# Slot tables kept on chip as one-hot products, and the first expert's weights loaded earlier, in a two-stage attention and expert kernel

### Which function is being tuned?

```python
x = x + xattn(_layernorm(x), ctx)
h = _layernorm(x)                      # then inside the second block:
h2 = h + self_attention(ln1(h))
h3 = ln2(h2).reshape(4096, 256)
logits = h3 @ wr;  probs = softmax(logits)
top1 = argmax(probs);  top2 = argmax(where(m1 > 0, -inf, logits))
loc1 = cumsum(m1, axis=0) - 1
loc2 = cumsum(m2, axis=0) - 1 + m1.sum(0)
m1 = m1 * (loc1 < C);  m2 = m2 * (loc2 < C)          # C = 1024
buf = zeros((8, C, 256))
buf = buf.at[top1, s1].set(h3, mode='drop')
buf = buf.at[top2, s2].set(h3, mode='drop')
y = 0.8 * (relu(buf @ w1 + b1) @ w2 + b2)            # by expert
moe = g1 * y[top1, s1] + g2 * y[top2, s2]
x = x + (h2 + moe)
```

### Which lines change?

The tables no longer go through HBM. A slot number is split in its low 7 bits (its partition) and its high bits (its column of 64). For each token tile and choice, two rows are built by comparing with a counting row: a one-hot row of 128 for the low part, and one of 64 for the high part that holds the token number (from 1) in place of a one. Their product on TensorE adds each token number into its place of a 128x64 table, and the table is summed over the steps on VectorE in `slot_ids`. GpSimd builds the rows of the first 15 sequences, where the scatters were (both in one place now); VectorE builds those of the last. TensorE takes the product of sequence b-1 just ahead of the ranks of sequence b. An empty place holds 0 and gets a spare row's number. The merge of first and second choices needs no transpose.

The first expert's w1 and w2 are loaded by the queue at the end of step 15, behind the shift rows; ScalarE writes the high halves at the beginning of step 16, VectorE the low halves in the middle of step 16. Their buffers are moved so that they lie over weights of the cross-attention that nothing reads any longer. The load of the second expert's weights goes behind the store of the gates.

```diff
+        NI = E * C // P
+        count_up, slot_pos, spare_id = keep("count_up", [P, P]), keep("slot_pos", [P, NI]), keep("spare_id", [P, NI])
+        slot_ids = keep("slot_ids", [P, 2, NI])
...
-        W1 = [(sc(f"W1h{k}", [P, KD, F], F32R), sc(f"W1l{k}", [P, KD, F], F32R)) for k in range(2)]
-        W2 = [(sc(f"W2h{k}", [P, FT, D], F32R), sc(f"W2l{k}", [P, FT, D], F32R)) for k in range(2)]
+        W1, W2 = [], []
+        for k in range(2):
+            W1.append((sc(f"W1h{k}", [P, KD, F], F32R), sc(f"W1l{k}", [P, KD, F], F32R)))
+            W2.append((sc(f"W2h{k}", [P, FT, D], F32R), sc(f"W2l{k}", [P, FT, D], F32R)))
...
+        def slot_rows(eng, signal):
+
+            for t in range(TT):
+                for a in range(2):
+                    eng.tensor_scalar(hot_lo[:, t, a, :], count_up[:, :], slot_at[:, 0, t, a:a + 1], None, ALU.is_equal)
+                    last = eng.tensor_scalar(hot_hi[:, t, a, :], count_up[:, 0:NI], slot_at[:, 1, t, a:a + 1],
+                                             tok_f[:, t:t + 1], ALU.is_equal, ALU.mult)
+            last.then_inc(signal, 1)
...
+        def pe_slots(pe, o):
+
+            for a in range(2):
+                for t in range(TT):
+                    last = pe.matmul(o[:, a * NI:(a + 1) * NI], hot_lo[:, t, a, :], hot_hi[:, t, a, :],
+                                     start=t == 0, stop=t == TT - 1)
+            return last
+
         def pe_ranks(pe, i):
             b = i - 3
             if not has(b):
                 return
             wait_dense(pe, "ranks", i)
+            o = dense("ranks")
+            if has(b - 1):
+                pe.wait_ge(slots_ready, b)
+                pe_slots(pe, o[:, P:P + 2 * NI])
             pe.wait_ge(masks_ready, b + 1)
             pe.wait_ge(macc_ready, b + 1)
             mm = [M[:, t, :, :].rearrange("p a e -> p (a e)") for t in range(TT)]
...
-            pe.wait_ge(ids_sel, 1)
-            pe.transpose(Dn[0][:, 0:NI], tabf[:, 0, :], ident[0:NI, 0:NI])
-            pe.transpose(Dn[0][:, NI:2 * NI], tabf[:, 1, :], ident[0:NI, 0:NI]).then_inc(idsT_full, 1)
+            pe.wait_ge(slots_ready, B)
+            pe_slots(pe, Dn[0][:, 0:2 * NI]).then_inc(slots_full, 1)
...
             def body(i):
                 xt_out(i, 0)
+                if is_late(i):
+                    weights(0, 0)
                 P3bT(i)
...
-            act.wait_ge(ids_ready, 1)
-            weights(0, 0)
             xtf(0, 0)
...
+                    if has(b - 1):
+                        dve.tensor_tensor(slot_ids[:, :, :], slot_ids[:, :, :],
+                                          dense("ranks")[:, P:P + 2 * NI].rearrange("p (a n) -> p a n", a=2), ALU.add)
                     dve.tensor_tensor(mr[:, :, :, :], dense("ranks")[:, 0:32].rearrange("p (t a e) -> p t a e", t=TT, a=2),
                                       M[:, :, :, :], ALU.mult).then_inc(dense_free[dbank["ranks"]], 1)
...
-                    if not first(b):
-                        dve.wait_ge(scattered, b * 64)
-                    link(dve.tensor_copy(tok_i[:, :], tok_f[:, :]))
-                    link(dve.tensor_scalar(tok_f[:, :], tok_f[:, :], float(S), None, ALU.add))
-                    dve.tensor_copy(slot_u[:, :, :], slot[:, :, :]).then_inc(slots_ready, 1)
+                    link(dve.tensor_copy(slot_u[:, :, :], slot[:, :, :]))
+                    dve.tensor_scalar(slot_lohi[:, 0, :, :], slot_u[:, :, :], P - 1, None, ALU.bitwise_and)
+                    link(dve.tensor_scalar(slot_lohi[:, 1, :, :], slot_u[:, :, :], 7, None, ALU.logical_shift_right))
+                    dve.tensor_copy(slot_at[:, :, :, :], slot_lohi[:, :, :, :]).then_inc(slots_split, 1)
+                    if isinstance(b, int) and b == B - 1:
+                        dve.wait_ge(slots_split, B)
+                        dve.wait_ge(tok_next, B - 1)
+                        slot_rows(dve, slots_ready)
                     link.done()
+
...
                 x_rec(i, 5)
                 y_out_T(i, 1)
                 lnx_stats(i + 2)
+                if is_late(i):
+                    weights(0, 0)
...
-            link = Chain(dve, b_link, 27, 0)
-            dve.wait_ge(ld_tab, 16)
-            dve.wait_ge(ld_tab2, 16)
-            dve.wait_ge(pool_b, 3)
+            link = Chain(dve, b_link, 25, 0)
             dve.wait_ge(cnt_full, 1)
             link(dve.tensor_copy(cnt[:, :], Dn[1][:, 0:16]))
-            link(dve.tensor_copy(tabf[:, :, :], tabs[:, :, :]))
-            link(dve.tensor_scalar(spos_i[:, :], spos_i[:, :], C - 1, None, ALU.bitwise_and))
-            link(dve.tensor_copy(spos[:, :], spos_i[:, :]))
-            link(dve.tensor_tensor(own_e[:, :], own_e[:, :], cnt[0:NI, 0:E], ALU.mult))
-            link(dve.tensor_reduce(cnt_own[:, :], own_e[:, :], AX_X, ALU.add))
-            link(dve.tensor_scalar(spos[:, :], spos[:, :], cnt_own[:, 0:1], None, ALU.is_lt))
-            link(dve.tensor_tensor(tabf[:, 0, :], tabf[:, 0, :], tabf[:, 1, :], ALU.subtract))
-            link(dve.tensor_tensor(tabf[:, 0, :], tabf[:, 0, :], spos[:, :], ALU.mult))
-            link(dve.tensor_tensor(tabf[:, 0, :], tabf[:, 0, :], tabf[:, 1, :], ALU.add))
-            dve.tensor_scalar(tabf[:, 1, :], spos[:, :], -1.0, 1.0, ALU.mult, ALU.add).then_inc(ids_sel, 1)
-            dve.wait_ge(idsT_full, 1)
-            dve.tensor_scalar(ids_all[:, :, 0], Dn[0][:, 0:NI], float(T - 1), None, ALU.min)
-            link(dve.tensor_scalar(ids_i[:, :], Dn[0][:, 0:NI], float(T - 1), None, ALU.min))
+            link(dve.tensor_tensor(first_own[:, :].rearrange("p (e c) -> p e c", e=E),
+                                   slot_pos[:, :].rearrange("p (e c) -> p e c", e=E), over(cnt[:, 0:E], E), ALU.is_lt))
+            dve.wait_ge(slots_full, 1)
+            link(dve.tensor_tensor(slot_ids[:, :, :], slot_ids[:, :, :],
+                                   Dn[0][:, 0:2 * NI].rearrange("p (a n) -> p a n", a=2), ALU.add))
+            link(dve.tensor_tensor(ids_f[:, :], slot_ids[:, 0, :], slot_ids[:, 1, :], ALU.subtract))
+            link(dve.tensor_tensor(ids_f[:, :], ids_f[:, :], first_own[:, :], ALU.mult))
+            link(dve.tensor_tensor(ids_f[:, :], ids_f[:, :], slot_ids[:, 1, :], ALU.add))
+            link(dve.scalar_tensor_tensor(ids_m[:, :], ids_f[:, :], 0.0, spare_id[:, :], ALU.is_equal, ALU.mult))
+            link(dve.scalar_tensor_tensor(ids_f[:, :], ids_f[:, :], -1.0, ids_m[:, :], ALU.add, ALU.add))
+            dve.tensor_scalar(ids_all[:, :, 0], ids_f[:, :], float(T - 1), None, ALU.min)
+            link(dve.tensor_scalar(ids_i[:, :], ids_f[:, :], float(T - 1), None, ALU.min))
             link(dve.tensor_scalar(gate_row[:, :], ids_i[:, :], P - 1, 6, ALU.bitwise_and, ALU.logical_shift_left))
             link(dve.tensor_scalar(ids_i[:, :], ids_i[:, :], 7, 1, ALU.logical_shift_right, ALU.logical_shift_left))
             link(dve.tensor_tensor(gate_at[:, :], gate_row[:, :], ids_i[:, :], ALU.add))
-            dve.tensor_copy(ids_all[:, :, 2], Dn[0][:, 0:NI])
-            dve.tensor_tensor(ids_all[:, :, 1], gate_at[:, :], Dn[0][:, NI:2 * NI], ALU.add).then_inc(ids_ready, 1)
+            link(dve.tensor_tensor(gate_at[:, :], gate_at[:, :], first_own[:, :], ALU.subtract))
+            dve.tensor_copy(ids_all[:, :, 2], ids_f[:, :])
+            dve.tensor_scalar(ids_all[:, :, 1], gate_at[:, :], 1.0, None, ALU.add).then_inc(ids_ready, 1)
...
-            def scatter(b, t):
-                if not has(b):
-                    return
+            def slots(b):
+                if not has(b) or isinstance(b, int) and b == B - 1:
+                    return
+                hold(pool, slots_split, b + 1)
+                if not first(b):
+                    hold(pool, tok_next, b)
+                slot_rows(pool, slots_ready)
                 hold(pool, slots_ready, b + 1)
-                if first(b):
-                    for s in zeroed:
-                        hold(pool, s, 16)
-                for a in range(2):
-                    pool.indirect_dma_start(slot_d[a], bass.IndirectOffsetOnAxis(slot_u[:, t, a:a + 1], 0),
-                                            tok_i[:, t:t + 1], None, bounds_check=E * C - 1,
-                                            oob_is_err=False).then_inc(scattered, 16)
+                pool.tensor_scalar(tok_f[:, :], tok_f[:, :], float(S), None, ALU.add).then_inc(tok_next, 1)
...
                 norm_p(i, 7)
-                scatter(i - 3, 0)
+                slots(i - 3)
                 norm_p(i, 0)
-                scatter(i - 3, 1)
                 norm_p(i, 1)
                 rs("n2", i - 2)
...
+            hold(pool, st_n2, B * 16)
             hold(pool, ids_ready, 1)
             for k in range(3):
...
             sp.wait_ge(pool_rest, 1)
-            sp.wait_ge(spare_ready, 1)
-            for a, ids in enumerate((no_ids, spare_ids)):
-                sp.dma_start(slot_d[a].rearrange("(p c) a -> p (c a)", p=P), ids).then_inc(zeroed[a], 16)
```

(125 more changed lines are left out.)

### What did one profiled run look like?

The page is one execution under the profiler, slowest core; times in us unless marked ns, Lnnn a source line. Parts: engine busy times, 40 slices in busy tenths (PEclk is TensorE's granted clock), DMA queues, the critical chain, the costliest instruction groups (busy, mean ns, idle before and its releaser), DMA issues.

```text
span 1767.8 us, 36660 instructions
## 1 busy us (share of the span) xinstructions
PE 1591.5 (90%) x12007; PEld 1272.7 (72%) x12007; DVE 1002.6 (57%) x2345; ACT 923.7 (52%) x2422; POOL 943.3 (53%) x1018
## 2 busy tenths in 40 slices
PE   5999999999999999999999999997662799999996
PEld 5777676676767677676767667665431799999996
DVE  3455566656666666666666566655443555555542
ACT  3554655546465554646555464654221566666652
POOL 3555555455455545545554545554112577777773
PEclk9999999999999999999999999998755899999998
DMA  4112213223121312312131221213212444444322
GB/s 129 53 41 67 79 38 85 71 54 95 34 80 39 84 61 61 95 35 79 39 84 58 56 90 43 70 35 79 87 34 73 135 97 97 97 98 98 51 43 25
DMA packets 131872, 122.44 MB, mean 69 GB/s; under 512 B 32832, under 2 KB 122816, under 8 KB 131776
## 3 DMA queue, kind: packets, MB, share of 16 engines
q1 hardware_dynamic: 115392, 104.33, 20.9%
q0 software_dynamic: 16384, 16.86, 5.8%
HBM read 69.89 MB, written 42.60 MB: 64 GB/s over the span
## 4 chain that ended last, share of the span: by engine, by line
PE 70%; DVE 10%; issue 5%; DMA 5%; SPq 4%; ACT 4%; POOL 1%; DVEq 0%; ACTq 0%; POOLq 0%
PE dense L353 7%; PE dense L554 6%; PE scores L429 6%; PE dense L354 5%; PE dense L355 5%; PE dense L361 5%; PE attn_out L510 5%; SPq L1846 3%; DVE self_neg_max L1214 3%; PE scoresT L490 3%; PE attn_out L528 3%; PE scoresT L473 3%; PE attn_out L353 3%; PE attn_out L354 3%; PE attn_out L355 2%
## 5 line engine op out<-in xcount | busy, mean ns | idle before, releaser
L1667 POOL TENSOR_SCALAR P_rows<-P_rows,rcx 128x256 f32<-128x256 f32 x512 | 464.4, 922 | 269.4 <-DVE rcx L1222 269.4
L900 ACT ACTIVATE P_rows<-scores,neg_max 128x256 f32<-128x256 f32 x512 | 235.4, 472 | 101.2 <-DVE neg_max L1206 101.2
L1206 DVE TENSOR_REDUCE neg_max<-scores 128x2 f32<-128x512 f32 x256 | 164.9, 686 | 148.6 <-PE scores L429 148.5
L1214 DVE TENSOR_REDUCE self_neg_max<-scores 128x2 f32<-128x512 f32 x256 | 164.2, 683 | 84.5 <-PE scores L448 84.0
L924 ACT ACTIVATE PT<-scoresT 128x512 f32<-128x512 f32 x256 | 138.9, 597 | 100.6 <-PE scoresT L490 99.3
L1538 DVE TENSOR_TENSOR Hl<-hid,Hh 128x512 fp32r<-128x512 f32 x128 | 86.0, 692 | 138.4 <-ACT Hh L1082 138.4
L909 ACT ACTIVATE PT<-scoresT 128x512 f32<-128x512 f32 x128 | 77.1, 602 | 163.7 <-PE scoresT L473 163.7
L429 PE MATMUL scores<-KT,QT 64*128 64x256 f32 x1024 | 142.8, 397 | 3.4 <-DVE self_neg_max L1214 1.4
L510 PE MATMUL attn_out<-PT,Vx 128*64 128x256 f32 x1024 | 140.8, 396 | 0.0
L1736 POOL DMA_INDIRECT out_rows<-ys,idx x64 | 113.5, 1774 | 49.6 <-DVE ys L1554 31.7
L473 PE MATMUL scoresT<-ident,P_rows 128*128 128x128 f32 x1024 | 136.5, 276 | 0.9 <-ACT PT L924 0.7
(11 more groups left out here) (246 smaller groups left out, 4469.3 us busy)
## 6 DMA issues: line engine op xcount, KB each, us to landing
self_q<-self_q_rows SPq DMA_DIRECT2D x128, 96.0 KB, 2.2
self_k<-self_k_rows SPq DMA_DIRECT2D x128, 96.0 KB, 2.3
self_q_rows<-q_parts_hi SPq DMA_DIRECT2D x64, 128.0 KB
self_k_rows<-k_parts_hi SPq DMA_DIRECT2D x64, 128.0 KB
w1s<-in_L_ffn_w SPq DMA_DIRECT2D x8, 1024.0 KB, 5.4
w2s<-in_L_ffn_w SPq DMA_DIRECT2D x8, 1024.0 KB, 8.1
xt<-in_x SPq DMA_DIRECT2D x16, 256.0 KB, 2.7
ct<-in_ctx SPq DMA_DIRECT2D x16, 256.0 KB, 2.7
```

The lines of the kernel that those rows point to most:

```text
L900: last = act.activation(PN[:, r, s, q, :], bank(Sn[s])[:, q, :], ACT.Exp, bias=nm[:, q, h:h + 1], accum_out=den[:, r, 2 * s + q:2 * s + q ...
L1206: dve.tensor_reduce(nm[:, :, 2 * t + s], bank(Sn[s]), AX_X, ALU.max, negate=True)\
L1214: dve.tensor_reduce(nmy[:, :, HT * (t // 4) + 4 * s + t % 4], bank(Sn[s]), AX_X, ALU.max, negate=True).then_inc(scores_free[s], 1)
L1667: last = pool.tensor_scalar(PN[:, t % 2, s, q, :], PN[:, t % 2, s, q, :], rcx[:, t % 2, 2 * s + q:2 * s + q + 1], None, ALU.mult)
```

### What were the times without the change?

| | us |
|---|---|
| time before, median of 3 | 1779.08 (1777.67 to 1780.21) |
| the profiled execution, its time | 1769.53 |
| the profiled execution, its span | 1767.8 |
| PE busy | 1591.5 (90%) |
| DVE busy | 1002.6 (57%) |
| ACT busy | 923.7 (52%) |
| POOL busy | 943.3 (53%) |

### What happened to the run time?

The kernel now needs 0.65% more time.

The changed kernel is slower: 1788.05 us (1784.92 to 1793.86) against 1777.27 us, ratio 1.0065, 95% interval 1.0047 to 1.0082. The profiled execution after took 1786.7 us, that of before 1769.53 us.

The account below looks back on a forecast made before the run. It took TensorE to bound the steps and a serial chain the way between stages. -14.6 + 7 + 5 + 0.5 gave -2, with some drain delay absorbed -3: 1776 us, range 1767 to 1788.

Parts of the forecast that it names:

- The handover: Between the stages, a serial chain: a shorter way to the slot ids and quicker gathers together give -14.6 us.
- Both priced parts: In the handover: last slots to slot ids 18.2 to 6.5 us, 11.7 gained; four gathers 9.6 to 6.7, 2.9 gained.
- The steps: First stage: four more products cost TensorE 0.5 us per step, in 12 steps 6, of which 5 count.
- The drain: From step 16: ScalarE waits for the early weights, so the serial drain moves by up to 7 us.
- The way to slower that was named: Drain delay whole, second expert's weights stall first groups 4 us, steps lose 10 us: 1786 us; slower had 0.25.
- the start: At the kernel's start: longer constants cost 0.5 us.

### Why was the prediction wrong?

The prediction was 1776 us, no or a small gain, from a sum of -2 to -3 us; the kernel takes 1788.05 us against 1777.27 us (ratio 1.0065, 1.0047 to 1.0082). The gain between the stages came about as forecast. Three costs outweigh it: about 10 us in the drain (the three last steps of the first stage, which bring in no new sequence), about 9 us in the steps before it, and 5 to 8 us in the second stage, for which the sum had no term.

- **The handover (from the last slots to the first expert product), forecast -14.6 us: right in total, in part by luck.** It took 33.5 us before and takes 18.4 us after, 15.1 less. Both priced parts fell short: the way to the slot ids gained 10.4 us where 11.7 were forecast, and the four gathers behind them 2.4 where 2.9 were. Another 2.3 us came between the last of these gathers and the first product (5.6 us before, 3.3 after), which had no price.
- **The steps, forecast +5 us: the mechanism right, the size off.** The price of the four products that a step gains, 0.5 us, was read from a row of eight records of the router, 1.03 us, as if these were eight products. They are four, since the trace shows an fp32 product as two records: the 64 products of the slot tables stand as 128 records. Four take 0.84 us on TensorE. With the clock held equal, the stretch of a step that holds them went from 17.24 to 17.93 us; with the products alone put into the kernel before it was 17.94 us, and with the products alone taken out of the changed kernel 17.26 us. That is 0.67 us a step. The wait behind it is 0.07 us longer with the change, with or without products; 12 steps make 8.9 us. (In the pair of profiles the steps 3 to 15 stand 13.4 us apart; the rest is longer waits of TensorE for the shift rows, which a DMA brings, and falls of the clock behind them, which differ between executions of one kernel.)
- **The drain, forecast up to +7 us with some of it absorbed: right for ScalarE, but nothing was absorbed, and more came.** ScalarE stood 6.25 and 1.96 us for the two weights at the start of the first drain step, its eviction for the router came 6.7 us later, and the drain grew from 106.3 to 116.6 us. With only the splitting of the weights moved one step later it took 109.1 us, and the kernel 1776.87 us (ratio 0.9989): 7.5 us are the wait. The other 2.8 us are only in part explained. The sum had priced no products in the drain, and the kernel before with nothing but such products has a drain of 109.3 us. But the kernel before with its code moved and no products has one of 108.4 us, and taking the products out of the changed kernel left 115.7 of the 116.6 us. By these two pairs the products are about 1 us, and where the rest comes from stays open.
- **The second stage: the step that was missing.** The sum put it at nothing, without a reason. The products make TensorE's program longer ahead of the second loop, which runs over the groups of slots. Before, this loop of 1667 instructions, which runs twice, lay across 7 blocks of 256 and no instruction packet came in its second pass; after, it lies across 8 blocks, ten more packets come in all (66 instead of 56 on the first instruction queue), and TensorE stands 2.02 and 2.36 us at the jump back, with the next products at 0.41 us instead of 0.28. The second stage took 377.3 us before and 385.5 us after. Moving the code of the changed kernel by 110 instructions that do nothing brought it to 377.0 us and the kernel to 1778.36 us (ratio 1.0009); the same move in the kernel before made it 6.6 us slower (ratio 1.0037; second stage 382.5 us), with a gap of 2.20 us at the jump and 66 packets. This is shown both ways.
- **The way to slower that was named, 1786 us,** had the drain's delay whole and 10 us in the steps, which is near what happened, and a stall of 4 us behind the second expert's weights, which did not: their splitting began 11.6 us after the first expert product, 10.9 us before. That its 1786 us is near the measured time is luck in this part.

The sum by these sizes: -15.1 + 10.3 + 8.9 + 0.4 (the start, forecast +0.5) and 5 to 8 for the loop, 9.5 to 12.5 us, against 10.8 us between the medians. What stays open is the size of single parts below some 4 us, since the parts don't add exactly in the ratios: taking out the wait of ScalarE gave 13.5 us by the ratios and 7.5 us in the drain of the profiles.

The tables alone, with the weights loaded and split where the kernel before did it, took 1780.96 us (ratio 1.0017, 1.0001 to 1.0033), with the stall of the loop still in it.

### What carries over to other kernels?

Work taken off a serial handover is worth its full length (here 15.1 us), but count what is added to every step on the engine that bounds the steps, and count records against products first: here an fp32 product is two records. An early load pays only if the engine that consumes it meets it late in its own order: with the weights split one step later, and loaded as early, the drain was 7.5 us shorter. After a change that lengthens the code ahead of a loop, look at the loop's first work at the jump for gaps put down to "issue" and compare the packets of the instruction queues: a few instructions of padding where the engine waits anyway can be worth more than the change: here they took the kernel from 1788.05 to 1778.36 us.

### What did the runs show of the hardware?

- TensorE kept a loop of 1667 instructions for its second pass where it lay across 7 blocks of 256 instructions (no packet on the first instruction queue in that pass), and fetched it again where it lay across 8. Three kernels of this case have it across 7 (56 or 57 packets, second stage 377.0 to 377.6 us) and five across 8 (66 packets, 382.0 to 385.5 us). A packet is 0.92 MB / 56 = 16.4 KB. The Trainium skill (Runtime: NRT & Kernel Launch, section Instruction fetch mechanics) says that the instruction memory is refilled in blocks of 16 KiB and is 128 KiB for TensorE, and that a taken branch to code outside the window forces a fetch; the packets and the gaps of 2.02 and 2.36 us agree. It also speaks of a window of two pages; here a jump back over seven blocks brought no packet, and the measurement decides. Eight blocks of 16 KiB would be 128 KiB, and yet the loop across eight did not stay.
- After a wait of TensorE for the shift rows in each step the granted clock fell in some steps and not in others, of the same kernel, from its full to its lower level (2.4 to 1.2 GHz). In step 3 the wait was 2.75 us in the changed kernel and 2.31 us before. The windows behind it (us, busy times of PE, PEld, DVE, ACT, POOL, granted clock, DMA share, GB/s) show the fall in the changed kernel, where 0.63 is the mean of both levels:

```profile
274.00:278.00 4.00, 1.25 (x8) 0.72 (x9) 0.77 (x3) 0.60 (x1) 3.92 (x6) 1.00 0.67 197
278.00:282.50 4.50, 4.50 (x22) 2.83 (x20) 2.11 (x5) 3.61 (x11) 0.91 (x2) 0.63 0.53 138
282.50:290.00 7.50, 7.50 (x72) 5.87 (x68) 3.29 (x9) 3.32 (x8) 4.47 (x5) 1.00 0.29 84
```

and none in the kernel before:

```profile
276.50:281.00 4.50, 4.21 (x34) 2.60 (x34) 1.98 (x5) 3.16 (x11) 1.59 (x2) 1.00 0.68 190
```

  The length of the wait alone does not tell: in another step of the changed kernel a wait of 1.72 us was followed by a fall. A fall costs 1.6 us (the same stretch of a step took 18.82 against 17.24 us). In the profile of the kernel before seven of the ten steps 4 to 13 had one, and with its code moved all ten; steps 3 to 15 took 973.1 and 980.2 us. So two single profiles can't be subtracted to a few microseconds: here the pair stood 17 us apart, and the medians 10.8.
